# A state-space layer with a mixture of experts: eight shared blocks run among the last two batches, block sums formed early, gates stored with the rows, a combine of plain adds

## What was changed

- On-chip memory is laid out in zones whose tensors follow each other in time, so that shared inputs, sums and expert weights have a place before the first stage ends.
- The pipeline's last two steps are written out by hand, and eight shared blocks instead of six are placed among them and before the tiles. `XQB` has two buffers (it had four), the up products two PSUM banks (four), the down products two slots (one).
- `presum` adds x1, rows and bias for all 16 blocks before the tiles; `shared_sum` adds a shared result straight from PSUM (ScalarE copied it before).
- The gate of a row is stored as a 130th column of the row. ScalarE multiplies the bias by it (`BG`), VectorE multiplies the result by it while adding `BG`. `dispatch` waits for the gates of its batch.
- `combine` is three adds of 128x512 instead of twelve multiply-adds of 128x128. In the last stage `shared_in` of block 10 + k follows the store of output block 2k + 1 in SyncE's queue, and `shared_sum(8 + k)` precedes `combine(2k + 1)` in VectorE's.

```diff
-NQE = 6
+NQE = 8
-STEPS = range(-3, NB + 2)
+STEPS = range(-3, NB - 1)
...
+            return WD[1][:, f % 2 * 512:f % 2 * 512 + 512]
...
+            return SM[:].rearrange("p (c e) -> p c e", e=P) if q.c % 2 else PA
...
+            def expert_weights(k):
+
+                if k == 0:
+                    for h in range(2):
+                        sp.wait_ge(v_gated[h], NB)
+                        sp.wait_ge(p_y[h], NB)
+                    sp.wait_ge(p_out, NB)
+                sp.dma_start(WE[:, 5 * k:5 * k + 5], d["we"][:, 5 * k:5 * k + 5]).then_inc(d_e, 16)
+
+            def shared_in(c):
+
+                wait(sp, p_s1, FS // P * (c - 1))
+                sp.dma_start(XQB[c % 2][:], dx2t[:, c // 2, c % 2 * QB:(c % 2 + 1) * QB]).then_inc(d_q[c % 2], 16)
+
+            def sums_in(c):
+
+                b, ts = c // 2, slice(c % 2 * 4, c % 2 * 4 + 4)
+                wait(sp, v_pre, c - QD + 1)
+                sp.dma_start(AQ[c % QD][:], dx1[b, :, ts]).then_inc(d_aq[c % QD], 16)
+                sp.dma_start(BQ[c % QD][:], dxn[b, :, ts]).then_inc(d_aq[c % QD], 16)
...
+            shared_weights()
+            sp.wait_ge(d_st, 16)
+            for c in range(2):
+                shared_in(c)
+            store_x1(NB - 2)
+            store_xn(NB - 2)
+            store(NB - 2)
+            sp.wait_ge(d_x1, 16 * (NB - 2))
+            for k in range(2):
+                sp.wait_ge(d_xn[k], 16 * (NB // 2 - 1))
+            sp.wait_ge(d_st, 16 * (NB - 2))
+            first_sums()
+            sp.wait_ge(v_zt, 1)
+            for k in range(SPARE):
+                sp.dma_start(dslot[NX * REG + k * P:NX * REG + (k + 1) * P], zt[:]).then_inc(d_z, 16)
+            shared_in(2)
+            store_x1(NB - 1)
+            expert_weights(0)
+            shared_in(3)
+            store_xn(NB - 1)
+            store(NB - 1)
+            expert_weights(1)
+            for c in range(4, 8):
+                sums_in(c)
+            expert_weights(2)
+            shared_in(4)
+            shared_in(5)
             sp.wait_ge(v_tab, 1)
             for e in range(NX):
                 at = sp.value_load(TTAIL[0:1, e:e + 1], min_val=0, max_val=NX * REG - P)
                 sp.dma_start(dslot[bass.ds(at, P)], zt[:]).then_inc(d_tail, 16)
-            sp.wait_ge(v_tab, 2)
+            sums_in(8)
+            shared_in(6)
+            sums_in(9)
+            sums_in(10)
+            shared_in(7)
+            sums_in(11)
             sp.wait_ge(d_x1, 16 * NB)
             for k in range(2):
                 sp.wait_ge(d_xn[k], 16 * (NB // 2))
-            for c in range(NQE):
-                sums_in(Tile(0, c, QD))
+            for c in range(12, NQ):
+                sums_in(c)
...
-            for c in range(NQE, NQE + QD):
-                shared_in(Tile(0, c, QD))
-            for c in range(NQE, NQE + QD):
-                sums_in(Tile(0, c, QD))
+            for c in range(NQE, NQE + 2):
+                shared_in(c)
             for k in range(WN):
                 sp.wait_ge(d_ys[k], 16 * len(range(k, NT, WN)))
             for c in range(QD - 1):
@@ -387,11 +428,9 @@
             for c in range(NQ):
                 if c + QD - 1 < NQ:
                     results_in(Tile(0, c + QD - 1, QD))
-                if NQE <= c and c + QD < NQ:
-                    sums_in(Tile(0, c + QD, QD))
                 block_out(Tile(0, c, QD))
-                if NQE + QD + c < NQ:
-                    shared_in(Tile(0, NQE + QD + c, QD))
+                if c % 2 and NQE + 2 + c // 2 < NQ:
+                    shared_in(NQE + 2 + c // 2)
             for k in range(2):
...
+                once(g, v_gk, m)
...
+            m, b = NB - 2, NB - 1
+            qmask(b)
+            normalised2(m)
+            x2t(m)
+            gates(m)
+            copies(m)
+            a.wait_ge(d_sw, 16 * 3)
+            shared(0)
+            shared(1)
+            table()
+            root2(b)
+            normalised2(b)
+            x2t(b)
+            shared(2, (0, 1))
+            table()
+            gates(b)
+            copies(b)
+            once(a, a_xc, b)
             a.sem_inc(a_first, 1)
-
-            a.wait_ge(d_sw, 16 * 3)
-            shared(Tile(0, 0, QD))
-            for c in range(NQE):
-                kept(Tile(0, c, QD), NQE - c)
+            shared(2, (2, 3))
+            for c in range(3, NQE):
+                shared(c)
...
+                wait(a, v_y, j.at(1, -3))
+                a.activation(BG[:, j.c % 4], WS[:, j.c % WN, F + FH:F + FH + P], ACT.Copy, scale=XS[j.c % UN][:, P + 1:P + 2]).then_inc(a_bg, 1)
...
             def top_c(m):
 
                 once(v, a_ex, m)
+                wait(v, d_sc[m % 2], ROWS * (m // 2))
                 link(v.tensor_reduce(SE[:], DT[:, :, 0:NE], AX.X, ALU.add))
                 link(v.reciprocal(RC[:], SE[:]))
-                v.tensor_tensor(GK[:, m], DT[:, :, NE:].rearrange("p c k -> p k c"),
+                v.tensor_tensor(XWB[m % 2][:, :, :, P + 1], DT[:, :, NE:].rearrange("p c k -> p k c"),
                                 RC[:].unsqueeze(1).broadcast_to([P, TOPK, C]), ALU.mult).then_inc(v_gk, 1)
 
...
+            T = QB // P
+
+            def presum(c):
+
+                v.wait_ge(d_aq[c % QD], 32 * (c // QD + 1))
+                v.tensor_tensor(YSH[:, c], AQ[c % QD][:], BQ[c % QD][:], ALU.add).then_inc(v_cs, 1)
+                v.wait_ge(v_cs, c + 1)
+                v.tensor_tensor(YSH[:, c], YSH[:, c], sb2[:].unsqueeze(1).broadcast_to([P, T, P]), ALU.add).then_inc(v_pre, 1)
+
+            def shared_sum(c):
+
+                v.wait_ge(p_s2, c + 1)
+                v.wait_ge(v_pre, c + 1)
+                v.tensor_tensor(YSH[:, c], d_slot(Tile(0, c, QD))[:], YSH[:, c], ALU.add).then_inc(v_ysh, 1)
+
+            m, b = NB - 2, NB - 1
+            gate(m, 0)
+            gate_z(m, 0)
+            tok_m(b)
+            row_ids(m)
+            x1(m)
+            ln2(m)
+            merge_a(b, 0)
+            ln2_scale(m)
+            merge_p(b, 0)
+            merge_q(b, 0)
+            merge_a(b, 1)
+            merge_p(b, 1)
+            merge_q(b, 1)
+            top_a(m)
+            top_b(m)
+            slots(m)
+            gate(b, 0)
+            gate_z(b, 0)
+            gate(b, 1)
+            gate_z(b, 1)
+            top_c(m)
+            presum(0)
+            presum(1)
+            row_ids(b)
+            x1(b)
+            ln2(b)
+            presum(2)
+            ln2_scale(b)
+            shared_sum(0)
+            presum(3)
+            top_a(b)
+            top_b(b)
+            shared_sum(1)
+            slots(b)
+            top_c(b)
...
+            presum(5)
+            presum(6)
+            shared_sum(5)
+            presum(7)
+            presum(8)
+            presum(9)
+            presum(10)
+            shared_sum(6)
+            for c in range(11, NQ):
+                presum(c)
...
             def give(j):
 
                 v.wait_ge(p_2, j.at(1, 1))
+                v.wait_ge(a_bg, j.at(1, 1))
                 wait(v, d_ys[j.c % WN], j.prior(WN, 16))
-                v.tensor_tensor(YT[j.c % WN][:], o_slot(j), WS[j.c % WN][:, F + FH:F + FH + P], ALU.add).then_inc(v_y, 1)
+                v.scalar_tensor_tensor(YT[j.c % WN][:], o_slot(j), XS[j.c % UN][:, P + 1:P + 2], BG[:, j.c % 4], ALU.mult, ALU.add).then_inc(v_y, 1)
...
             def combine(q):
 
-                b, c = q.pair()
-                k = q.c % QD
-                YO = OQ[q.c % 2]
-                if q.c >= NQE:
-                    block_sum(q)
-                v.wait_ge(v_sum, q.c + 1)
-                v.wait_ge(d_qy[k], q.uses(QD, 16 * TOPK))
+                Y = YQ[q.c % QD]
+                v.wait_ge(d_qy[q.c % QD], q.uses(QD, 16 * TOPK))
+                v.tensor_tensor(Y[:, 0], Y[:, 0], Y[:, 1], ALU.add).then_inc(v_cq, 1)
+                v.wait_ge(v_ysh, q.c + 1)
+                v.tensor_tensor(Y[:, 2], Y[:, 2], YSH[:, q.c], ALU.add).then_inc(v_cq, 1)
+                v.wait_ge(v_cq, 2 * q.c + 2)
                 wait(v, d_o2[q.c % 2], q.prior(2, 16))
-                for r in range(TOPK):
-                    for t in range(T):
-                        so_far = YSH[:, q.index(), t] if r == 0 else YO[:, t]
-                        x = v.scalar_tensor_tensor(YO[:, t], YQ[k][:, r, t], GK[:, b, r, c * T + t:c * T + t + 1], so_far, ALU.mult, ALU.add)
-                    if r < TOPK - 1:
-                        x.then_inc(v_cq, 1)
-                        v.wait_ge(v_cq, q.at(TOPK - 1, r + 1))
-                x.then_inc(v_q, 1)
+                v.tensor_tensor(OQ[q.c % 2][:], Y[:, 0], Y[:, 2], ALU.add).then_inc(v_q, 1)
 
             for c in range(NQ):
+                if c % 2:
+                    shared_sum(NQE + c // 2)
                 combine(Tile(0, c, QD))
 
...
+            def s_up(c, fs=range(FS // P)):
+
+                for f in fs:
+                    if f == 0:
+                        t.wait_ge(d_q[c % 2], 16 * (c // 2 + 1))
```

(212 more changed lines are left out.)

96 lines of the change are left out of this document (37 added, 59 removed).

## What the kernel has to compute

```python
x = x + mamba(layernorm(x))                       # x: 8 batches x 1024 tokens x 128
h = layernorm(x)
shared = gelu(h @ sW1 + sb1) @ sW2 + sb2          # 128 -> 512 -> 128, every token
w = softmax(h @ gW + gb)                          # 15 experts
topv, topi = top_k(w, 3)
gated = (one_hot(topi, 15) * topv[..., None]).sum(-2)
router = einsum('ebtd,bte->btd', experts(h), gated)   # each expert 128 -> 256 -> 128, gelu
return x + (shared + router + h)
```

## Where the time went without the edit

| what | measured |
|---|---|
| busy share of the span | PE 86%, DVE 71%, ACT 60%, POOL 49% |
| `dispatch` of batch 6 / of batch 7 starts | 355.8 / 392.1 us |
| last `dispatch` transfer starts | 421.7 us |
| first expert tile's weights copied | 449.3 us |
| PE turns to the shared blocks of the last stage | 718.0 us |
| results of the tiles are read back from | 723.9 us |
| PE busy and granted clock, 345 to 365 us | 12.62 of 20 us, 0.83 |
| PE busy and granted clock, 365 to 385 us | 8.84 of 20 us, 0.71 |
| PE busy and granted clock, 385 to 405 us | 5.05 of 20 us, 0.52 |
| PE busy and granted clock, 740 to 760 us | 20.00 of 20 us, 1.00 |
| DVE busy, 760 to 800 us | 38.95 of 40 us |
| DMA, 740 to 760 us | 321 GB/s |
| one 128x512 add of VectorE in the last stage | 0.60 to 0.70 us |
| issue of `out` on SyncE's queue | 0.38 us and more |
| a store of X2T, 512 KB, issue to landing | 3.7 us (median) |

### Profiler output for the unedited kernel

How to read it: one execution, slowest core, us unless ns; L and a number is a source line. 1 busy time by engine, 2 the same in 40 slices (tenths; PEclk the granted TensorE clock), 3 DMA queues, 4 the chain that set the end, 5 groups by cost and what they waited for, 6 DMA issues and landing times.

```text
span 811.4 us, 17016 instructions
## 1 busy us (share of the span) xinstructions
PE 698.4 (86%) x4606; PEld 560.6 (69%) x4606; DVE 572.7 (71%) x1786; ACT 488.6 (60%) x1217; POOL 398.7 (49%) x402
## 2 busy tenths in 40 slices
PE   3889989898989999864299799999999999999990
PEld 1657777777777777663167788888877777767770
DVE  4677989898989797763814556655665555527998
ACT  5596959788787776633153466666666666644430
POOL 0000027373737374777670477777777777740000
PEclk9699999999999999987599899999999999999995
DMA  7310123332322323225735233333333333459992
GB/s 190 78 53 27 53 92 101 105 98 80 100 81 85 99 84 100 86 92 181 296 119 188 80 91 103 97 112 103 98 100 106 102 100 99 149 195 306 330 286 64
DMA packets 118239, 99.61 MB, mean 123 GB/s; under 512 B 14814, under 2 KB 103011, under 8 KB 118018
## 3 DMA queue, kind: packets, MB, share of 16 engines
q1 hardware_dynamic: 105410, 73.23, 30.7%
q0 software_dynamic: 12736, 25.30, 8.9%
HBM read 54.51 MB, written 44.87 MB: 122 GB/s over the span
## 4 chain that ended last, share of the span: by engine, by line
PE 44%; DVE 18%; issue 14%; POOL 8%; ACT 8%; DMA 5%; SPq 2%; DVEq 0%; ACTq 0%; POOLq 0%
POOL dy L415 8%; PE PMW L1313 5%; DVE OQ L1043 5%; DVE CA L732 4%; PE WD L1305 4%; PE WD L1215 3%; PE WD L1086 3%; PE PA L1223 3%; PE SM L1096 3%; PE PMW L1183 2%; DMA XQB<-dx2t 2%; PE PA L1305 2%; ACT XN L479 2%; PE PMW L1172 2%; PE SM L1305 2%
## 5 line engine op out<-in xcount | busy, mean ns | idle before, releaser
L408 POOL DMA_INDIRECT dslot<-XW,PU x192 | 196.3, 1022 | 231.0 <-DVE PU L887 174.9
L415 POOL DMA_INDIRECT dy<-YT,XS x206 | 202.3, 982 | 92.6 <-issue 51.8
L1011 DVE COPY WS<-WE 128x642 f32 x206 | 105.5, 512 | 96.1 <-issue 96.1
L1313 PE MATMUL PMW<-WS,HT 128*128 128x128 f32 x824 | 126.3, 276 | 0.0
L648 ACT ACTIVATE XTT<-WD 128x128 f32<-128x128 f32 x206 | 57.0, 277 | 101.6 <-PE WD L1297 101.6
L1313 PEld LDWEIGHTS PMW<-WS,HT 128*128 128x128 f32 x824 | 109.4, 193 | 0.2 <-ACT HT L655 0.2
L1305 PE MATMUL WD<-XTT,WS 128*128 128x128 f32 x416 | 71.1, 295 | 9.7 <-issue 2.6
L1305 PEld LDWEIGHTS WD<-XTT,WS 128*128 128x128 f32 x416 | 55.0, 193 | 28.4 <-issue 24.7
L1017 DVE TENSOR_TENSOR YT<-PMW,WS 128x128 f32<-128x128 f32 x206 | 59.6, 289 | 13.2 <-PE PMW L1313 8.6
L655 ACT ACTIVATE HT<-WD,WS 128x128 f32<-128x128 f32 x208 | 64.4, 366 | 3.6 <-PE WD L1305 3.6
L732 DVE SCALAR_TENSOR_TENSOR CA<-WD,conv_w,CA 128x1023 f32<-128x1023 f32 (+2 forms) x48 | 61.2, 1280 | 7.0 <-ACT CA L441 5.7
(11 more groups left out here) (167 smaller groups left out, 1463.0 us busy)
## 6 DMA issues: line engine op xcount, KB each, us to landing
XS<-dslot SPq DMA_DIRECT2D x206, 64.5 KB, 1.9
YQ<-dy SPq DMA_DIRECT2D x48, 256.0 KB, 4.2
WE<-in_we_dram SPq DMA_DIRECT2D x1, 4815.0 KB, 18.3
XL<-in_x_dram SPq DMA_DIRECT2D x8, 512.0 KB, 4.5
XR<-in_x_dram SPq DMA_DIRECT2D x8, 512.0 KB, 5.8
dx<-X SPq DMA_DIRECT2D x8, 512.0 KB
dxn<-XW SPq DMA_DIRECT2D x8, 512.0 KB, 3.6
dx2t<-X2T SPq DMA_DIRECT2D x8, 512.0 KB, 3.7
```

The costliest lines, as they stand in the source:

```text
L408: g.indirect_dma_start(dslot.ap(), bass.IndirectOffsetOnAxis(ap=PU[m % 2][:, k, t:t + 1], axis=0), XWB[m % 2][:, k, t, :], None).then_inc( ...
L415: g.indirect_dma_start(dy.ap(), bass.IndirectOffsetOnAxis(ap=XS[j.c % UN][:, P:].bitcast(U32), axis=0), YT[j.c % WN][:], None, bounds_chec ...
L1011: v.tensor_copy(WS[j.c % WN][:], WE[:, e]).then_inc(v_ws, 1)
L1313: x = t.matmul(o_slot(j), HT[j.c % 4][:, h], WS[j.c % WN][:, F + FH + P + h * P:F + FH + P + (h + 1) * P], start=(h == 0), stop=(h == FH - 1))
```

## Timing with the edit

Slower: a run takes 22.2% more time than it did.

The changed kernel took 1.222 times the time of the kernel before (95% interval 1.2121 to 1.2319): 988.93 and 994.33 us against 809.96 to 815.33 us (median 810.31, mean 811.5). Two further executions of it ran at a lower granted clock (0.71 and 0.77) and took 1172.05 and 1118.1 us; they are left out of the ratio, and are why the median of all four is 1056.21 us. The profiled execution took 994.33 us, and its span is 992.5 us.

What follows compares the result with a forecast made beforehand. Before the tiles the kernel was taken to be bound by the shared blocks. The forecast was 810.5 - 12 (earlier tiles) + 13 (last-stage cycle) + 8 (TensorE's clock) = 819.5 us, range 803 to 836 us.

Steps and rivals of the forecast that it cites:

- The tile stage would hold its time: Tile stage: no change in time, with GpSimd close to its rate and ScalarE having room for one more copy.
- ScalarE's additional copy fits into the tile: Tile stage: ScalarE waits 0.49 us a tile for TensorE, so one more copy of about 0.28 us fits.
- A cycle through input, products, sum and output in the last stage: Last stage: input, products, sum and combine wait in a ring, 13.4 us a turn for two output blocks; 13 us lost.
- 8 us more for TensorE's clock: Last stage: TensorE, busy half of each turn, gets a lower granted clock; 8 us added.
- The tiles would begin 12 us earlier: Before the tiles: shared blocks moved into idle time let tiles start near 437 us instead of 449.3, minus 12 us.
- the later start of batch 6's dispatch: Before the tiles: batch 6's dispatch waits for the gates and starts some 6 us later.
- The dispatch of the kernel before: Before the tiles: GpSimd's dispatch in the old kernel was taken to end near 423 us.
- The sign: Whole kernel: slower; chances 0.50 for slower by over 1%, 0.36 for within 1%, 0.14 for faster by over 1%.

## Afterwards

### Why the prediction was wrong

**The tile stage would hold its time: wrong, and the main cause.** The prediction looked at the work of each engine (GpSimd near its rate, ScalarE with room for one more copy) and passed over a changed order: the copy of the weights for tile j+3, which stood ahead of the add for tile j in VectorE's queue, now stands behind it. The add waits for the down product of tile j, and so the copy waits for it too. In TensorE's queue the up product of tile j+3, which needs this copy, stands ahead of the down product of tile j+1. Down product, add, copy and up product form a loop of 2.02 us, where a tile took 1.29; over 206 tiles that is 148.6 of the 181.1 us lost, and the main cause of the result. With the copy ahead of the add again and nothing else changed, the tile stage took 265.1 us instead of 412.3 and the kernel 843.58 us; the kernel before with only this order changed took 946.44 us instead of 811.94 (one execution). The eight weight buffers did not help: what held the copy back was its place in the queue, not a buffer.

The Trainium skill, page "Perfetto Trace Analysis", section "Tensor Engine Instruction (MATMUL, LD_WEIGHTS)", says that VectorE's and ScalarE's queues are strictly first in, first out. The trace agrees: the copy started 0.26 or 0.27 us after the start of the add ahead of it in nearly every tile, and before it in none. The same page, section "Roofline", says that a kernel is held up by stalls and dependencies if the use of both TensorE and memory is low. The trace agrees in so far as both fell together while the waits grew: TensorE was busy 61.27 of 100 us instead of 93.54, and the transfers moved 65 GB/s instead of 102.

**ScalarE's additional copy fits into the tile: right, though its size was off.** Estimated at 0.28 us, it took 0.41. With the order mended and the copy kept, the tile stage was 1.4 us longer than before; with this copy and the gate removed and the swapped order kept, it stayed at 399.9 us.

**A cycle through input, products, sum and output in the last stage: right, too small.** Predicted was a turn of 13.4 us for two outputs (its terms add to 13.3) and a loss of 13 us, with 8 us more for TensorE's clock, 21 in all; the stage grew by 29.7 us and the turn took 16.5. Down product (3.58 us) and adds were as estimated, and the load took 3.0 to 3.7 us, once 4.7. The mis-sized term is the 8 us for the clock: the six up products in this cycle took 5.5 to 6.7 us each, 37.7 in all, where six of 3.44 us make 20.6, at granted clocks of 0.68 to 0.76 between 900 and 980 us. That is 17 us, 9 more than allowed for, and about the whole gap. Running the down product ahead of the next up product cut this stage from 125.0 to 83.2 us: the cycle was shown, not only argued. About 10 us of this gain came with the higher clock that TensorE was granted once it no longer stood still in each turn.

**The tiles would begin 12 us earlier: not so.** The prediction counted from the first copy of expert weights, at 449.29 us; in the changed kernel it began at 449.31, and the first result came 2.8 us later than before. In three other executions, of kernels with the same program up to this copy, it began at 440.1 to 444.0 us and the first result came 2.5 to 6 us earlier than before. This point moved by up to 9 us with nothing changed, so one trace does not size the term. The same holds for the later start of batch 6's dispatch, estimated at 6 us: it was 12.2 us in the changed kernel (368.0 against 355.8, the gates being formed 5.8 us behind the slot numbers, behind other work of VectorE) and 3.8 to 6.6 us in the other three. The dispatch of the kernel before was also taken to end near 423 us, from a last transfer at 421.7; the last one began at 426.75.

What all traces with this hand-over share is a wait that the prediction did not have: when the last shared product was done (at 444.97 us in the changed kernel), TensorE stood still for 7.1 us, and for 7.1 to 7.9 us in the others. It waits for VectorE's sum of that block, and this sum stands behind five blocks' early sums and three weight copies; TensorE's first work on a tile began 0.9 us after this sum did, in every one of them. From the first weight copy to the first result it took 7.3 to 7.8 us, and 4.6 in the kernel before. No run moved this sum, so what it costs is read from traces and not shown by an experiment. Inputs still waited beside the expert weights too (11.2 us from 393.82); issuing one input earlier moved the first result by 2.7 us, less than the spread, and what else sets the start stays open.

**The sign was forecast rightly, the size not**: 9 us slower against 181. The sign came from the cycle in the last stage, which was real; most of the loss came from the tile stage, which the sum had at nothing. Without the swapped order the same kernel was 4.1% slower than before (3.7 to 4.5%), and with both loops removed 1.3% faster (0.9 to 1.6%). So all other parts of the change together brought some 1.3%; no run separates the early sums, the moved blocks and the plain adds. The two orders of issue cost far more.

### What to carry to other kernels

When a diff swaps two lines on one engine, follow what each waits for and who waits for it around a full turn across all queues; a wait put ahead of independent work makes that work wait as well, and eight buffers did not change that here. Sum the latencies of each such loop and compare them with the busiest engine's time for one turn. Here the mark of such a loop was a period of 2.02 to 2.03 us in nearly every tile while every engine was busy for less of the time. The releaser that a profile names may have ended long before: look for what ended just before the start.

### What the runs showed of the hardware

- TensorE lost speed when it stood still in each turn. In the last stage of the changed kernel it was busy 10 to 13 of every 20 us between 900 and 980 us, at granted clocks of 0.68 to 0.76. After 6.8 us without work, the eight instructions of an up product took 6.69 us, and the down product right behind them 3.58 us, as at full clock. One 128x512 product of the up step took 869 ns on average from 850 us to the end, and 592 ns at the median in the kernel that runs the down product first.
- A copy of 128x128 with one scale for each partition, from memory other than PSUM, took ScalarE 409 ns; a copy from PSUM without a scale took 278 ns. Source and scale both differ, and no run separates them.
